# Weighed values: key tiles in the order 0, 7, 1, 6, 2, 5, 3, 4

**Trace summary.** One profiled execution on the slowest core, in us unless ns is written; L12 is line 12 of the kernel. 1 busy time (PEld: TensorE's weight loads), 2 busy tenths in 40 slices (PEclk: granted clock), 3 DMA queues, 4 the chain that ended last, 5 costly groups with the idle time before them and its releaser, 6 DMA issues.

```text
span 380.7 us, 5674 instructions; the slowest of 8 cores (378.8 to 380.7 us)
## 1 busy us (share of the span) xinstructions
PE 364.6 (96%) x2273; PEld 325.8 (86%) x2273; DVE 244.2 (64%) x487; ACT 157.6 (41%) x299; POOL 87.2 (23%) x65
## 2 busy tenths in 40 slices
PE   5799999999999999999999999999999999989994
PEld 4799998989898989898989897899879797868883
DVE  2664446767676765736676769594958777685235
ACT  2674617161626263616252451527161625241420
POOL 2635303220231114030603060304121120012001
PEclk9699999999999999999999999999999999999998
DMA  7639976203020302030202110030202000100001
GB/s 175 238 122 332 311 226 227 83 2 138 2 83 3 139 1 84 0 138 2 83 3 92 49 69 15 0 139 0 83 2 83 3 29 0 53 4 0 2 0 55
DMA packets 5913, 29.19 MB, mean 77 GB/s; under 512 B 640, under 2 KB 640, under 8 KB 5504
## 3 DMA queue, kind: packets, MB, share of 16 engines
q1 hardware_dynamic: 5888, 28.84, 22.7%
HBM read 28.31 MB, written 0.52 MB: 76 GB/s over the span
## 4 chain that ended last, share of the span: by engine, by line
PE 72%; DVE 20%; ACT 2%; DMA 2%; issue 2%; SPq 0%; POOLq 0%; DVEq 0%; POOL 0%
PE accum L831 19%; PE accum L861 16%; PE accum L843 6%; PE accum L910 6%; PE score L878 5%; DVE ternary L653 5%; PE score L1004 4%; DVE is_less L650 4%; PE tp L886 3%; PE accum L925 3%; PE accum L911 3%; DVE acc L746 3%; PE accum L1029 3%; PE score L886 2%; DVE values L611 2%; DMA raw_v<-wv 2%
## 5 line engine op out<-in xcount | busy, mean ns | idle before, releaser
L407 POOL TENSOR_TENSOR w_kqo<-raw_kqo,w_kqo 128x1536 fp32r<-128x1536 f32 (+2 forms) x17 | 56.2, 3305 | 228.1 <-ACT w_kqo L480 228.1
L861 PE MATMUL accum<-w_v,tokens 128*128 128x256 f32 x768 | 100.9, 288 | 3.7 <-DVE tokens L601 3.7
L861 PEld LDWEIGHTS accum<-w_v,tokens 128*128 128x128 f32 x768 | 96.9, 195 | 5.1 <-DVE tokens L601 3.9
L831 PE MATMUL accum<-tokens,w_kqo 128*128 128x512 f32 x384 | 93.1, 392 | 0.6 <-DVE acc L746 0.6
L831 PEld LDWEIGHTS accum<-tokens,w_kqo 128*128 128x128 f32 x384 | 70.8, 188 | 15.3 <-issue 1.3
L533 ACT ACTIVATE probs<-score,small 128x512 f32<-128x512 f32 x48 | 32.7, 685 | 52.8 <-DVE small L686 40.5
L490 ACT ACTIVATE values<-accum 128x512 fp32r<-128x512 f32 x32 | 19.1, 597 | 81.1 <-PE accum L861 81.1
L700 DVE TENSOR_TENSOR pt_low<-tp,pt_low 128x512 fp32r<-128x512 f32 x32 | 22.0, 686 | 33.5 <-ACT pt_low L539 33.5
L611 DVE TENSOR_TENSOR values<-accum,values 128x512 fp32r<-128x512 f32 x32 | 22.0, 688 | 23.6 <-ACT values L490 23.6
L878 PE MATMUL score<-keys,qt 128*128 128x512 f32 x144 | 35.7, 391 | 0.0
L611 DVE TENSOR_TENSOR keys<-accum,keys 128x512 fp32r<-128x512 f32 x32 | 21.8, 682 | 20.4 <-ACT keys L490 20.4
(11 more groups left out here) (109 smaller groups left out, 480.5 us busy)
## 6 DMA issues: line engine op xcount, KB each, us to landing
raw_kqo<-wkqo SPq DMA_DIRECT2D x15, 768.0 KB, 5.1
ternary_f<-w SPq DMA_DIRECT2D x3, 2816.0 KB, 15.6
raw_v<-wv SPq DMA_DIRECT2D x8, 512.0 KB, 6.3
ternary_f<-x SPq DMA_DIRECT2D x8, 256.0 KB, 7.7
raw_kqo<-wkqo SPq DMA_DIRECT2D x1, 512.0 KB, 8.9
keys_f<-xq SPq DMA_DIRECT2D x1, 512.0 KB, 3.6
out<-values_f SPq DMA_DIRECT2D x2, 256.0 KB, 2.0
mask<-mask_in SPq DMA_DIRECT2D x1, 256.0 KB, 8.9
```

The source lines that it names most:

```text
L407: nc.gpsimd.tensor_tensor(w_kqo[:, n % 2, 1, first:last], raw_kqo[:, first:last], f32(w_kqo[:, n % 2, 0, first:last]), ALU.subtract).then_ ...
L831: ins = nc.tensor.matmul(bank(op)[:, :], w_kqo[:, head % 2, a, c * E:(c + 1) * E], xnt[:, b, c, half_of(half)], start=(c == 0 and n == 0), ...
L861: ins = nc.tensor.matmul(bank(op)[:, k * 2 * E:(k + 1) * 2 * E], xnt[:, a, c, q_tile(2 * part + k)], w_v[:, pair % 2, b, c * 2 * E:(c + 1) ...
```

**Timings so far.**

- time, median of 2 runs: 383.1 us (382.68 to 383.52)
- the profiled execution's own time: 382.79 us
- its span, slowest core: 380.7 us (all cores 378.8 to 380.7)
- PE, TensorE matmul: 364.6 us busy, 96% of the span
- PEld, TensorE weight load: 325.8 us, 86%
- DVE, VectorE: 244.2 us, 64%
- ACT, ScalarE: 157.6 us, 41%
- POOL, GpSimd: 87.2 us, 23%

**Computes.**

```python
q = jnp.einsum('bsd,hed->bhse', x, W_Q)
k = jnp.einsum('bsd,hed->bhse', x, W_K)
v = jnp.einsum('bsd,hed->bhse', x, W_V)
scores = jnp.einsum('bhse,bhme->bhsm', q, k) * scale
scores = jnp.where(causal, jnp.float32(-1000000000.0), scores)
pattern = jax.nn.softmax(scores, axis=-1)
z = jnp.einsum('bhsm,bhme->bhse', pattern, v)
out = jnp.einsum('bhse,hde->bsd', z, W_O)
...
x = x + _layernorm(_L0_attn_ref(_layernorm(x, axis=-1), ...), axis=-1)
x = x + _layernorm(_L0_ffn_ref(_layernorm(x, axis=-1), ...), axis=-1)
```

**Modification.** The eight key tiles are taken from both ends in turn (with four tiles: 0, 3, 1, 2). The matmuls themselves are the same. The two waits on the transposed blocks, one ahead of key tile 0 and one ahead of key tile 4, become one wait ahead of all, for every block that the stage reads.

```diff
-                for j in range(key_tiles):
-                    if j % HK == 0:
-
-                        pe.wait_ge(s_t_free, 3 * h + (3 if j else 1 if end <= P else 2))
-
+
+                order = [j for n in range(key_tiles // 2) for j in (n, key_tiles - 1 - n)]
+                pe.wait_ge(s_t_free, 3 * h + (1 if end <= P else 3))
+                for j in order:
                     first = max(begin, OWN * j)
                     v = v_low[:, pair % 2] if j < HK else v_high
                     p = low[:, :, j, first:end] if j < HK else high[:, :, j - HK, first - P:]
                     col = j % HK * 2 * E + lane * E
-                    nc.tensor.matmul(z_bank(op)[:, :, first:end], v[:, 0, col:col + E], p, start=(j == 0), stop=False)
+                    nc.tensor.matmul(z_bank(op)[:, :, first:end], v[:, 0, col:col + E], p, start=(j == order[0]), stop=False)
                     ins = nc.tensor.matmul(z_bank(op)[:, 0, first:end], v[:, 1, col:col + E], p[:, 0], start=False,
-                                           stop=(j == key_tiles - 1))
+                                           stop=(j == order[-1]))
                 ins.then_inc(s_acc, 1)
```

**Effect.** The edit cost 0.62% of the run time.

The kernel with the change takes 385.0 us (median of 11 runs, 384.43 to 385.91) beside 382.8 us for the kernel before (10 runs): a ratio of 1.0062, 95% interval 1.005 to 1.0073, or 2.4 us more on 382.8 (1.9 to 2.8; the two medians lie 2.2 us apart). The forecast was 383.5 us, in a range of 381.4 to 385.2.

What follows compares the result with a forecast made beforehand. The prediction took TensorE as the busy engine of the changed stage, with weight loads pacing its narrow products. Its sum was 383.1 - 0.5 (order) + 0.9 (wait in the last head) = 383.5 us, range 381.4 to 385.2.

Steps and rivals of the forecast that it cites:

- The alternation can't gain, since one load runs ahead: Value products: each costs the longer of itself and one load, whatever the order; estimated gain 0.5 us over 15 heads.
- The slack that the forecast hoped to save: Value products where narrow follows wide: some slack may be saved, 0.03 us in a head, 0.5 us over 15 heads.
- The single wait moves eight products behind the gap, 0.9 us, and it reaches the end: Last head, second query tile: eight products move behind 338.88 us; the transpose and the end come about 0.9 us later.
- A fallen clock is the strongest way to slower, not the likeliest case: Before the last stage: gap grows from about 1 to 2 us, half rate follows, 387 us; over 2% slower: chance 0.03.

**Why the forecast of the time held, and where its sum was short.**

The kernel became 2.4 us slower (1.0062, interval 1.005 to 1.0073) because of one wait in one place: in the last head, the second query tile may no longer begin with the key tiles whose probabilities are ready, and waits for the last transposed block. That costs twice. About 0.9 us is plain delay, and about 1.6 us, the mean of the eight cores, is TensorE at half clock after an idle gap of 2.0 us. Shown by: with the last tile alone put back the kernel took 1.000 (0.998 to 1.002) of the time before; with the single wait alone, in the old order, 1.0069 (1.0043 to 1.0094); with the change and its gap filled with useless products 1.0029 (1.0011 to 1.0047, on another chip, against the kernel before on that chip).

Two places in the last head mark the times below: its fillers, eight products of 512 columns whose result nothing reads, ahead of the second query tile, and the first product of the feed-forward part behind it.

- **"The alternation can't gain, since one load runs ahead": the mechanism held; its small gain was over-sized.** The forecast gave 0.5 us for 15 heads; from the first weighed values to the last head's fillers the kernels took 289.52 and 289.45 us (means of eight cores), 0.07 us. This small gain comes back in other kernels: the old order with the single wait took 289.53 us, the new order with the last tile put back 289.45 us, and the new order with the gap filled 289.45 us in its first run. In the rows of a middle head the load of the next product's weights starts with a product, and at the earliest 0.11 us after the load before it. A long product therefore hides one load, and no second one. The load starts of a middle head, from the second load to the first of the next stage, span 1.99 us in both orders. The slack that the forecast hoped to save where a narrow product follows a wide one does show at one place: behind a wide pair the products of 64 and 32 columns start 0.03 us apart, where they were 0.11 us apart in a row of narrow ones. But the wide product behind them gives it back: from 448 columns to the next start it was 0.29 us instead of 0.21. In the Trainium skill, "TensorE: Matmul & The Clock Gate", section "LDWEIGHTS (loading the stationary operand)", a load's time goes by its columns; an estimate from its formula is 107 ns for 128. The trace agrees at a granted clock of 1.00, where the closest loads of a middle head start 0.11 us apart. It does not agree at 0.50, where the loads behind the gap start 0.21 to 0.22 us apart, and there the measurement decides.
- **"The single wait moves eight products behind the gap, 0.9 us, and it reaches the end": this step held.** On the one core of the profiled execution that kept its clock, and on all eight cores with the gap filled, the time from the last head's fillers to the first product of the feed-forward part grew from 7.06 to 7.96 us. Behind that point nothing caught up: 38.6 to 39.0 us to the end in every case.
- **"A fallen clock is the strongest way to slower, not the likeliest case": this step failed.** The forecast saw the gap grow from 1 to 2 us and named the consequence, a fall of the clock, with 387 us, but left it out of the sum, at nothing. It happened on seven of eight cores of the profiled execution, and on all eight with the wait alone; with the gap of 0.98 us it happened on none of the sixteen cores seen in the kernel before and with the last tile put back. On the slowest core the clock read 0.50 from 338 to 344 us, and the same work took 10.60 us instead of 7.96, so 2.64 us were lost there; the mean over eight cores is 9.53 less 7.96, 1.57 us. The sum should have been: 0.07 us less for the order, 0.9 for the delay, 1.6 for the clock, 2.4 us in all. The measured ratio gives 2.4 as well, but that close a meeting is partly chance, since these are means over the cores of one execution and the time is that of the slowest core. The forecast's difference was 0.4 us (0.9 less 0.5): it lacked the 1.6 of the clock and had 0.4 too much for the order. Its price for the fallen clock was too high where it named one, 3.5 us (387 less 383.5) beside 1.6 on the mean and 2.8 on the worst core. That the range of 381.4 to 385.2 us still held the 385.0, near its upper end, is luck as far as the clock goes: nothing in the sum stood for it.

The eight early products did two jobs in the kernel before: their own, and keeping TensorE busy between the fillers and the last block, so that 0.98 us of the gap was left. The fillers end about two microseconds before the block is ready. The single wait took the second job away. That the block comes so late is VectorE's order of work, as its rows have it on the core that kept its clock (no run moved it):

```profile
335.43 0.68 DVE L700 TENSOR_TENSOR pt_low<-tp,pt_low 128x512 fp32r<-128x512 f32 x1
336.03 0.74 DVE L623 SCALAR_TENSOR_TENSOR values_f<-acc,small,keys_f 128x512 f32<-128x512 f32 x1
336.81 0.69 DVE L615 BATCH_NORM_STATS2 small<-values_f 128x6 f32<-128x512 f32 x1
337.54 0.18 DVE L617 BATCH_NORM_AGGREGATE small<-small 128x2 f32<-128x6 f32 x1
337.63 0.66 DVE L700 TENSOR_TENSOR pt_high<-score,pt_high 128x512 fp32r<-128x512 f32 x1
```

VectorE has no idle time between these rows. The residual and the layer norm's statistics of the first query tile stand between the second block and the third, and the third comes last, though ScalarE had written its high part by 335.24 us on this core (0.60 us from 334.64). In heads 0 to 14 this costs nothing, since products that need no transposed block fill the time: TensorE's waits after the change name this block once in the whole span, with 2.0 us.

**What to carry to other kernels.**

A wait that is merged with a later one cost nothing here where both had long been met (heads 0 to 14); look for the one stage, often at the end of the program, where the first was met early, and count both what is delayed and how long the engine then idles. Put an idle gap of TensorE into the sum at the price of the slow clock behind it, and not only at its own length, when a neighbouring place in the program already holds fillers against just that. And where each product waits for its own weights and only one load runs ahead, as in the rows here, don't expect much from another order of the products: it gained 0.07 us in the whole kernel.

**What the runs showed of the hardware that was not expected.**

A gap of 2.0 us between long stretches of work was enough for the granted clock to fall from 1.00 to 0.50 (2.4 to 1.2 GHz): on seven of eight cores with the change, and on all eight with its single wait alone. A gap of 0.98 us left it at 1.00 on all eight cores of the kernel before, and on all eight with the last tile put back. When it fell differed: on the change's slowest core with the fourth product after the gap, on the slowest core of the kernel with the wait alone after all sixteen products, and on one core never, though the gap was 1.99 to 2.00 us on all. How long it stayed low differed too: over the ten microseconds from 337 us the mean granted clock was 0.83 on thirteen of these sixteen cores, 0.66 on two and 1.00 on one. So the same work behind the gap lost 0 to 2.8 us from core to core (7.96 to 10.75 us from the fillers to the first product of the feed-forward part): 1.15 to 1.54 us on the thirteen, 2.64 and 2.79 us on the two. What sets the moment and the length of the fall, no run here shows. The Trainium skill, "TensorE: Matmul & The Clock Gate", Part 1, describes a clock gate with these two levels, and a moment of switching that varies from run to run of one kernel; the traces agree, with 0.50 and 1.00, and with this spread between the cores of one execution.

The pace of weight loads fell with the clock: in the last tile of the change the loads of 128 columns started 0.10 to 0.13 us apart on the core at 1.00, and 0.21 to 0.22 us apart on the slowest core at 0.50. So the narrow products gave no shelter from the slow clock: the same sixteen took 1.85 us and 3.07 us, on the latter core with the first few at full rate.
